# Causal attention: scores of a later batch between turned probabilities and their product, output rows behind the next projection and scores

### What is the reference?

```python
h = _rmsnorm(x, ln1_w)
q = (h @ wq.T).reshape(Bx, Tx, NH, HD).transpose(0, 2, 1, 3)
k = (h @ wk.T).reshape(Bx, Tx, NKV, HD).transpose(0, 2, 1, 3)
v = (h @ wv.T).reshape(Bx, Tx, NKV, HD).transpose(0, 2, 1, 3)
q = q * cos + _rotate_half(q) * sin
k = k * cos + _rotate_half(k) * sin
k = jnp.repeat(k, NREP, axis=1)
v = jnp.repeat(v, NREP, axis=1)
scores = jnp.einsum('bhtd,bhsd->bhts', q, k) / jnp.sqrt(jnp.float32(HD))
scores = jnp.where(causal[None, None], scores, jnp.float32(-1e+30))
att = jax.nn.softmax(scores, axis=-1)
y = jnp.einsum('bhts,bhsd->bhtd', att, v).transpose(0, 2, 1, 3).reshape(Bx, Tx, Cx)
x = x + y @ wo.T
```

### What does the change do?

TensorE's order within a pass was project 0, attend 0, scores 2, turn 1, attend 1, scores 3, turn 2, project 1, attend 2, scores 4, turn 3, attend 3, scores 5, turn 4, output rows; batches from 4 on are those of the next pass. It becomes attend 0, turn 1, scores 3, attend 1, turn 2, project 1, scores 4, attend 2, turn 3, scores 5, attend 3, turn 4, project 0 of the pass after next, scores 6, output rows. One projection and one batch's scores move ahead of the loop, and the last two passes stand behind it. VectorE's list follows the same order. The lists of ScalarE, GpSimd and the DMA queue stay as they are.

```diff
--- before.py
+++ after.py
@@ -2172,16 +2172,26 @@
                 mm = pe.matmul(ps[0:TM, ROWS, C * j:C * j + C], yT[:, TM * j:TM * j + TM], woT[:], start=True, stop=True)
             mm.then_inc(pe_y.mark("y"), 1)
 
-        def one_pass(i, end=False):
-
-            for n in range(NU):
-                if n % 2 == 0 and not end:
-                    project(n // 2, i + 1)
-                attend(n, i)
-                if not (end and n + 2 >= NU):
-                    scores(n + 2, i)
-                if not (end and n + 1 >= NU):
-                    turn(n + 1, i)
+        def one_pass(i, follow=2):
+
+            attend(0, i)
+            turn(1, i)
+            scores(3, i)
+            attend(1, i)
+            turn(2, i)
+            if follow:
+                project(1, i + 1)
+                scores(4, i)
+            attend(2, i)
+            turn(3, i)
+            if follow:
+                scores(5, i)
+            attend(3, i)
+            if follow:
+                turn(4, i)
+                if follow > 1:
+                    project(0, i + 2)
+                scores(6, i)
             to_rows(i)
 
         for p in range(2):
@@ -2189,9 +2199,12 @@
         for n in range(2):
             scores(n, 0)
         turn(0, 0)
-        with pe.Fori(0, NP - 1) as i:
+        project(0, 1)
+        scores(2, 0)
+        with pe.Fori(0, NP - 2) as i:
             one_pass(i)
-        one_pass(NP - 1, end=True)
+        one_pass(NP - 2, follow=1)
+        one_pass(NP - 1, follow=0)
         phase_end(m, pe, ph)
 
     def scalar(act):
@@ -2343,22 +2356,33 @@
             at = bass.ds(i * GJ, GJ)
             dve.tensor_tensor(m.y[:, at, :], ps[0:TM, ROWS, 0:GJ * C].rearrange("p (j c) -> p j c", c=C), m.y[:, at, :], ALU.add).then_inc(dve_y.mark("y"), 1)
 
-        def one_pass(i, end=False):
-            for n in range(NU):
-                if n % 2 == 0 and not end:
-                    rotate(n // 2, i + 1)
-                normalise(n, i)
-                if not (end and n + 2 >= NU):
-                    shift(n + 2, i)
+        def one_pass(i, follow=2):
+            normalise(0, i)
+            shift(3, i)
+            normalise(1, i)
+            if follow:
+                rotate(1, i + 1)
+                shift(4, i)
+            normalise(2, i)
+            if follow:
+                shift(5, i)
+            normalise(3, i)
+            if follow:
+                if follow > 1:
+                    rotate(0, i + 2)
+                shift(6, i)
             add_rows(i)
 
         for p in range(2):
             rotate(p, 0)
         for n in range(2):
             shift(n, 0)
-        with dve.Fori(0, NP - 1) as i:
+        rotate(0, 1)
+        shift(2, 0)
+        with dve.Fori(0, NP - 2) as i:
             one_pass(i)
-        one_pass(NP - 1, end=True)
+        one_pass(NP - 2, follow=1)
+        one_pass(NP - 1, follow=0)
         phase_end(m, dve, ph)
 
     def gpsimd(pool):
```

### What did one profiled run look like?

One profiled execution on the slowest core, in us unless ns is written; L12 is line 12 of the kernel. 1 busy time (PEld: TensorE's weight loads), 2 busy tenths in 40 slices (PEclk: granted clock), 3 DMA queues, 4 the chain that ended last, 5 costly groups with the idle time before them and its releaser, 6 DMA issues.

```text
span 2167.5 us, 38818 instructions
## 1 busy us (share of the span) xinstructions
PE 1719.3 (79%) x11340; PEld 1207.4 (56%) x11340; DVE 1229.6 (57%) x2590; ACT 861.9 (40%) x1930; POOL 350.2 (16%) x244
## 2 busy tenths in 40 slices
PE   6995767653447469999999997968888776999998
PEld 5984655542214237777777776547777662333333
DVE  4335454454346425666666664567888663565555
ACT  2233343332220235555555554434444442333433
POOL 0003000000000000000000000004444404566552
PEclk9999677666677558999999999979999857999999
DMA  6643000000000423221221223640000016555551
GB/s 115 107 65 107 0 1 0 0 1 5 0 0 21 104 65 75 52 55 49 55 54 49 55 50 88 221 137 23 19 19 18 12 35 138 114 107 107 110 117 30
DMA packets 189972, 128.91 MB, mean 59 GB/s; under 512 B 90432, under 2 KB 175800, under 8 KB 188408
## 3 DMA queue, kind: packets, MB, share of 16 engines
q1 hardware_dynamic: 189912, 128.17, 25.6%
HBM read 94.29 MB, written 33.56 MB: 59 GB/s over the span
## 4 chain that ended last, share of the span: by engine, by line
PE 61%; DVE 15%; ACT 11%; issue 6%; DMA 4%; SPq 2%; ACTq 0%; POOL 0%; DVEq 0%; POOLq 0%
PE banks L2751 8%; PE banks L480 5%; PE banks L2764 5%; PE banks L1616 4%; PE banks L1632 4%; PE banks L2136 3%; PE banks L1604 3%; PE banks L1628 3%; PE banks L1831 3%; PE banks L1590 2%; ACT jo_q L1675 2%; ACT jo_pr L1684 2%; PE banks L688 2%; PE banks L2149 1%; PE banks L672 1%
## 5 line engine op out<-in xcount | busy, mean ns | idle before, releaser
L2374 POOL TENSOR_TENSOR ca_k<-ca_t 128x290 f32<-128x290 f32 x32 | 25.6, 799 | 1157.0 <-DVE ca_t L2311 1157.0
L2887 POOL TENSOR_TENSOR ex_gz<-ex_z,ex_gate_rows 64x928 f32<-64x928 f32 x80 | 183.2, 2318 | 142.9 <-DMA ex_gate_rows<-gates_d 114.4
L1726 DVE TENSOR_REDUCE jo_max<-banks 116x4 f32<-116x580 f32 x160 | 121.9, 762 | 146.1 <-PE banks L1604 146.1
L2823 ACT ACTIVATE ex_silu<-banks 128x464 f32<-128x464 f32 (+2 forms) x220 | 122.5, 557 | 205.1 <-PE banks L2752 202.1
L2864 DVE TENSOR_TENSOR ex_hid<-banks,ex_silu 128x464 f32<-128x464 f32 x160 | 102.4, 641 | 151.2 <-ACT ex_silu L2823 147.3
L2751 PE MATMUL banks<-ex_z,ex_wup 64*128 64x464 f32 x320 | 157.8, 593 | 11.6 <-issue 11.6
L1632 PEld LDWEIGHTS banks<-jo_v,jo_pt 128*116 128x116 f32 x1280 | 156.8, 183 | 13.2 <-issue 0.3
L2752 PE MATMUL banks<-ex_gz,ex_wup 64*128 64x464 f32 x320 | 157.9, 594 | 0.0
L1632 PE MATMUL banks<-jo_v,jo_pt 128*116 128x65 f32 x1280 | 150.8, 261 | 0.0
L1730 DVE TENSOR_TENSOR jo_sc<-banks,jo_max 116x580 f32<-116x580 f32 x160 | 121.9, 762 | 10.9
L1604 PE MATMUL banks<-jo_x,jo_q 64*116 64x145 f32 x1280 | 122.9, 311 | 1.2 <-ACT jo_q L1675 0.9
(11 more groups left out here) (440 smaller groups left out, 3656.7 us busy)
## 6 DMA issues: line engine op xcount, KB each, us to landing
po_cx<-ctx_d SPq DMA_DIRECT2D x64, 290.0 KB, 4.0
ex_gate_rows<-gates_d SPq DMA_DIRECT2D x20, 928.0 KB, 7.0
ctx_d<-jo_ctx SPq DMA_DIRECT2D x64, 280.0 KB
img<-in_x SPq DMA_DIRECT2D x96, 128.0 KB, 4.1
ex_gate_tail<-gates_d SPq DMA_DIRECT2D x160, 76.1 KB
jo_x<-xt_d SPq DMA_DIRECT2D x128, 36.2 KB, 2.1
ca_z<-zt_d SPq DMA_DIRECT2D x64, 72.5 KB, 2.2
ex_z<-zt_d SPq DMA_DIRECT2D x40, 116.0 KB, 2.6
```

Of the source, the lines that this page charges most:

```text
L2887: pool.tensor_tensor(gz[s][low, 2 * k:2 * k + 2].rearrange("c e (j p) -> c e j p", j=JG), z[s][low].rearrange("c (j p) -> c j p", j=JG).un ...
```

### How fast was the old version?

| | |
|---|---|
| time, median of 3 runs | 2169.42 us (2168.44 to 2172.01) |
| the profiled execution | 2169.29 us, span 2167.5 us |
| TensorE matmul (PE) busy | 1719.3 us, 79% |
| TensorE weight load (PEld) busy | 1207.4 us, 56% |
| VectorE (DVE) busy | 1229.6 us, 57% |
| ScalarE (ACT) busy | 861.9 us, 40% |
| GpSimd (POOL) busy | 350.2 us, 16% |

### What was expected?

VectorE was taken to limit the gain, with TensorE almost equally loaded, at 13.8 us a pass instead of 15.70. The sum was 2169.4 - 28 + 1, about 2142 us, range 2134 to 2154.

### What happened to the run time?

The kernel now needs 1.2% less time.

The kernel now takes 2147.11 us, the median of four runs (2136.88 to 2150.64), against 2170.72 us before (four runs, 2168.44 to 2172.70). The ratio is 0.9884 with a 95% interval from 0.9845 to 0.9922. The profiled execution took 2150.64 us, the longest of the four.

What follows compares the result with a forecast made beforehand.

Steps and rivals of the forecast that it cites:

- The main cause: Two products a pass wait for ScalarE's copy, 2.3 us a pass; a later batch's scores fill both gaps.
- shift and exponential get more time: Scores move one step further ahead, giving shift and exponential more time; no size was given.
- 13.4 us for TensorE alone: TensorE's need per pass once the product's waits go: 15.70 - 2.3 = 13.4 us.
- about 13.5 us for VectorE: VectorE's need per pass: 13.1 us busy plus some 0.4 us of small gaps between dependent normalising steps.
- The allowance for the fit: Two engines of almost the same load will not fit perfectly, so a pass was expected at 13.8 us.
- The named limit: VectorE's reciprocal multiplication, 450 ns on average, stretching in all four batches would keep half the loss: near 2155 us.
- The longer start: A projection, scores and shift ahead of the first product may give 1 us back.
- The slower end that was named: VectorE's late rotation and shift make scores wait for GpSimd's keys, 0.5 us a pass beyond the gaps: 2177 us; slower 0.03.
- The forecast of 27 us: Attention phase: 1.9 us saved in each of some 15 passes, 28 us, with 1 us given back at the start.

### Why was the prediction right?

The forecast was 2142 us, with 2134 to 2154 us as the range, and the median was 2147.11 us.

**The main cause.** In the old order two of the four products in a pass followed their own transposition at once, and TensorE stood idle for about 1.1 us each time while ScalarE copied the turned probabilities back (0.76 us, plus hand-over). These waits were 36.0 us in a stretch of 245 us. With the scores of a later batch in each of those two places, the product's waits fell to 1.9 us, the pass from 15.70 to 13.75 us, and the phase from 262.9 to 235.8 us, which is 27.1 us. With the scores only moved one batch ahead, and the two gaps left open, the kernel took 2170.67 us (ratio 0.9993, 0.9977 to 1.0010). So it is the filled gap that pays and not the longer lead, and it pays only under the two conditions below. The other part of the change, one projection moved in front of the output rows, was not run alone; in the old order the output rows did not wait (0.0 us), so there was no wait there for it to remove.

**The lead is a condition, not a gain.** The prediction said only that shift and exponential get more time. When the gap was filled without that time, by scores that the very next transposition depends on, the wait went from the product to the transposition: 61.4 us for the exponential, and a kernel of 2261.12 us (ratio 1.0408), part of it through a granted clock of 0.76 in a stretch of 63 us where it was 1.00 before.

**The length of the pass.** The forecast took 13.4 us for TensorE alone, about 13.5 us for VectorE (13.1 us busy and 0.4 us of small gaps), and 13.8 us for both, because two engines of almost the same load would not fit perfectly; measured were 13.75 us. With VectorE's multiplication by the reciprocals left out, the pass fell to 13.43 us with TensorE busy throughout, so TensorE's 13.4 us was right. VectorE's load was put too high: in the changed kernel it was busy for 12.8 us of a pass and idle for about 1 us. What it adds is one dependency and not its load: the output rows wait for its last normalised batch, which costs 0.32 us. The allowance for the fit was not worked out from rows, and that it came out at this size is partly luck.

**The named limit.** If VectorE's multiplication by the reciprocals had been stretched in all four batches of a pass, the kernel was to end near 2155 us. In the steady passes of the changed kernel one of four took 1.23 us and three took 0.24 us, a mean of 475 ns against 450 ns before.

**The longer start.** Some 1 us was allowed for it. From the first projection to the first output rows it was 27.0 us before (1460.1 to 1487.1) and 28.0 us after (1464.6 to 1492.6).

**What the prediction did not see.** It treated the new place of one projection, ahead of the scores and the output rows, as order without a price. It is a necessary half of the change. With that projection left at the head of the next pass, TensorE reached the output rows 1.46 us too early in every pass, its granted clock fell after every second of these waits, to 0.50 at the lowest, and the kernel took 2179.21 us, slower than before (ratio 1.0032, 1.0014 to 1.0049). So the time came out right although this step had no term in the sum. The slower end that was named, scores waiting for GpSimd's keys, did not come up in any trace.

**The rest of the sum.** The forecast of 27 us was that of the phase, and the phase gave 27.1 us. The whole kernel's medians differ by 23.6 us, and in the two profiled executions the other phases were 8.4 us longer after than before: 4.5 us ahead of the phase, 0.3 us in the router's and 3.6 us in the experts'. In the five profiled executions of the other kernels (the one before and four variants), the code ahead of the phase, the same in all, took 1455.4 to 1463.6 us, and the experts 364.4 to 370.7 us, the longest of them in the kernel with only the longer lead. Shifts of 4.5 and 3.6 us are no larger than these spreads, and the kernel before alone spread over 13 us in 19 runs. So nothing shows that the change lengthened the other phases, and the 5 us between forecast and median are within what executions differ by. In the changed kernel's experts phase the VectorE multiplication of two SBUF tiles that runs beside GpSimd's large ones was busy for 69.4 us instead of 63.1 us; why, was not settled.

### What carries over to other kernels?

When a product waits for the copy of its own transposition, put independent work of a later unit between the two, but check that the unit is far enough ahead: filling with the scores that the very next transposition needs cost 88 us here, a lower clock included, while filling with those of one batch further on, together with a projection moved in front of the output rows, gained 24 us. Then follow each engine's list to the last operation of the pass as well: without that projection the same filling lost 6 us. A wait that a faster TensorE newly runs into can cost more than its length, because the granted clock may fall after it.

### What did the runs show of the hardware?

In the changed kernel with one projection put back to the head of the pass, an idle stretch of TensorE of 1.47 us was followed by a granted clock of 0.50 of full speed, 1.2 instead of 2.4 GHz, although TensorE was busy in all of the 2.9 us ahead of it and all of the 7 us behind it. One pass later an idle stretch of 1.46 us, also with TensorE busy in all of the 2.9 us ahead of it, left the clock at 1.00. So the length of the wait alone does not decide. In the kernel before, two waits of about 1.1 us in every pass left the clock at 1.00. What makes the difference was not tried.

The same VectorE multiplication, 128 x 80 elements with both inputs in SBUF, took 0.24 us alone and 1.23 us while GpSimd multiplied the queries by their table (`ca_tab_q`). VectorE and GpSimd rows of the changed kernel (start, length, instruction):

```profile
1557.04 1.23 DVE L2348 TENSOR_TENSOR ca_rows<-ca_rows,ca_rs 128x80 f32<-128x80 f32 x1
...
1560.55 0.24 DVE L2348 TENSOR_TENSOR ca_rows<-ca_rows,ca_rs 128x80 f32<-128x80 f32 x1
```

```profile
1555.59 2.59 POOL L2403 TENSOR_TENSOR ca_qz<-ca_q,ca_tab_q 128x580 f32<-128x580 f32 x2
```

The long one starts inside GpSimd's stretch of 1555.59 to 1558.18 us and ends 0.09 us after it; the short one starts when GpSimd has long been done. The Trainium skill, GPSIMD Engine Reference, section 1 "Specifications", lists GpSimd's SBUF interfaces as shared with VectorE, with contention for VectorE instructions that have two SBUF inputs. This trace agrees: 1.23 us beside GpSimd and 0.24 us without it.
